# A graph network on one core: the closing barrier of its five programs without GpSimd's drain

### Which function is being tuned?

```python
def _egnn_conv(x, src, dst, edge_attr, W_msg, W_edge, W_root, b):
    msg = x[src] @ W_msg + edge_attr @ W_edge
    agg = jax.ops.segment_max(msg, dst, num_segments=x.shape[0])
    agg = jnp.where(jnp.isneginf(agg), 0.0, agg)
    return agg + x @ W_root + b
...
c1 = jax.nn.leaky_relu(_egnn_conv(X, src, dst, edge_attr, W1_msg, W1_edge, W1_root, b1))
c2 = jax.nn.leaky_relu(_egnn_conv(c1, src, dst, edge_attr, W2_msg, W2_edge, W2_root, b2))
...
x = _layernorm(x + c2, axis=-1)
```

### What was edited?

```diff
-        block = ctx.enter_context(nc.Block())
+        block = ctx.enter_context(nc.Block(no_gpsimd_drain=True))
```

### What did one profiled run look like?

How to read it: one execution, slowest core, us unless ns; L and a number is a source line. 1 busy time by engine, 2 the same in 40 slices (tenths; PEclk the granted TensorE clock), 3 DMA queues, 4 the chain that set the end, 5 groups by cost and what they waited for, 6 DMA issues and landing times.

```text
span 1036.2 us, 22693 instructions
## 1 busy us (share of the span) xinstructions
PE 907.3 (88%) x5835; PEld 646.4 (62%) x5835; DVE 876.1 (85%) x3440; ACT 777.0 (75%) x2114; POOL 770.8 (74%) x793
## 2 busy tenths in 40 slices
PE   4799999999999899899799999999878888888860
PEld 2466666666666566566576766766667666666650
DVE  6899999989998899789888888888889888888880
ACT  3599999999999898799688888888655555555560
POOL 7777777777777777777777777777657777777775
PEclk9899999999999999999899999999989999999995
DMA  7578889888888788878577777777877676667640
GB/s 200 152 208 251 268 233 258 262 234 259 259 245 259 222 230 254 243 203 253 155 231 215 226 208 216 223 210 209 245 223 243 197 206 199 206 202 200 204 124 27
DMA packets 118257, 224.39 MB, mean 217 GB/s; under 512 B 25906, under 2 KB 46002, under 8 KB 118130
## 3 DMA queue, kind: packets, MB, share of 16 engines
q1 hardware_dynamic: 93042, 184.37, 59.1%
q0 software_dynamic: 25088, 38.59, 14.9%
HBM read 135.85 MB, written 87.00 MB: 215 GB/s over the span
## 4 chain that ended last, share of the span: by engine, by line
POOL 50%; issue 22%; ACT 12%; PE 8%; DVE 5%; DMA 2%; ACTq 0%; SPq 0%; POOLq 0%; DVEq 0%
POOL out_rows L475 19%; POOL XG L435 16%; POOL YE L435 15%; ACT YN L715 8%; ACT H L688 2%; DVE ST L879 2%; ACT C L694 1%; PE p_h L496 1%; PE p_c L524 1%; PE p_dst L579 1%; DVE H L855 1%; DMA YE<-in_xrows,dsti 1%; DVE NM L898 1%; PE p_x L504 1%; DMA XA<-agg_src 1%
## 5 line engine op out<-in xcount | busy, mean ns | idle before, releaser
L715 ACT ACTIVATE YN<-Y,NM,RS 128x96 f32<-128x96 f32 x686 | 266.6, 463 | 44.9 <-DVE NM L898 44.9
L435 POOL DMA_INDIRECT XG<-table,aggi x196 | 193.5, 987 | 71.0 <-issue 61.5
L475 POOL DMA_INDIRECT out_rows<-YE,outi x196 | 196.8, 1004 | 64.9 <-issue 58.8
L435 POOL DMA_INDIRECT YE<-in_xrows,dsti x196 | 190.0, 969 | 59.8 <-issue 59.8
L435 POOL DMA_INDIRECT XG<-in_xrows,srci x196 | 188.8, 963 | 60.1 <-issue 59.4
L496 PE MATMUL p_h<-XT,wr 128*96 128x512 f32 x306 | 158.0, 597 | 1.1 <-issue 1.1
L524 PEld LDWEIGHTS p_c<-wr,H 128*128 128x128 f32 x880 | 112.5, 194 | 47.2 <-issue 25.1
L879 DVE BATCH_NORM_STATS2 ST<-Y 128x6 f32<-128x96 f32 x784 | 141.2, 240 | 0.0
L524 PE MATMUL p_c<-wr,H 128*128 128x96 f32 x880 | 117.6, 277 | 11.3 <-DVE C L863 11.3
L929 DVE TENSOR_TENSOR_SCAN SC<-RUN,SC,p_msg 96x512 f32<-96x512 f32 x96 | 122.1, 1272 | 3.2
L762 ACT ACTIVATE HDR<-HD 96x512 f32<-96x512 f32 x49 | 30.8, 628 | 107.6 <-DMA HD<-z_dst 107.6
(11 more groups left out here) (145 smaller groups left out, 2116.3 us busy)
## 6 DMA issues: line engine op xcount, KB each, us to landing
XT<-in_xcols SPq DMA_DIRECT2D x98, 384.0 KB
out_rows<-YN SPq DMA_DIRECT2D x98, 384.0 KB
RUN<-same_run SPq DMA_DIRECT2D x98, 192.0 KB
SB<-in_src_flat SPq DMA_DIRECT2D x49, 256.0 KB
root_src<-RT SPq DMA_DIRECT2D x49, 192.0 KB
table<-ROW SPq DMA_DIRECT2D x49, 192.0 KB
z_dst<-HD SPq DMA_DIRECT2D x49, 192.0 KB
agg_src<-XG SPq DMA_DIRECT2D x49, 192.0 KB, 4.1
```

The lines of the kernel that those rows point to most:

```text
L435: pool.indirect_dma_start(out=to, out_offset=None, in_=rows, in_offset=bass.IndirectOffsetOnAxis(ap=idx, axis=0))\
L475: pool.indirect_dma_start(out=out, out_offset=bass.IndirectOffsetOnAxis(ap=outi[:, t:t + 1], axis=0), in_=YE[:, t, :], in_offset=None).the ...
L715: last = act.activation(YN[:, c % NYN, r, :], Y[:, c % NY, r, :], ACT.Identity, bias=NM[:, c % NLN, r:r + 1], scale=RS[:, c % NLN, r:r + 1])
```

### What were the times without the change?

| what | before |
|---|---|
| median of 3 runs | 1039.2 us (1038.74 to 1041.2) |
| profiled execution, its own time | 1037.99 us |
| its span in the trace | 1036.2 us |
| granted TensorE clock, mean | 0.973 |
| busy: PE, DVE, ACT, POOL | 907.3, 876.1, 777.0, 770.8 us |
| chain that ended last, by engine | POOL 50%, issue 22%, ACT 12%, PE 8% |
| GpSimd's scatters (line 475) | 196, 196.8 us, 1004 ns each |

### What did the forecast say?

GpSimd's queue of scatters was taken to set the end until the last transfer, then GpSimd's closing work. Taking 3.3 us for drains off 1039.2 us gave 1035.9 us, range 1031.8 to 1039.6.

### Faster or slower?

The edit saved 0.78% of the run time.

With the block made without GpSimd's drain the kernel took 1031.4 us (median of 5 runs, 1029.63 to 1034.08) against 1039.2 us before. The ratio is 0.9922, with a 95% interval of 0.9901 to 0.9943: between 5.9 and 10.3 us less. The profiled execution took 1032.45 us, its span 1030.7 us.

A forecast was written before the change was run, and what follows sets the result against it.

The forecast's parts named there:

- Where the change acts: Only after the last scatter, through at 1027.30 us: 8.9 us to the span's end, at most 7.2 us after the data.
- The size of the drain: At the program's end: GpSimd's drain plus the other engines' dropped drains get about 3.3 us of 7.2 us.
- The prediction's own alternative: At the program's end: GpSimd's drain owns nearly all of the 7.2 us stretch, giving about 1032.5 us; no separate chance.
- The reason for the size: In GpSimd's closing drain: it has to clear a queue that has carried 784 indirect transfers; no price per transfer given.
- The counter-argument in the prediction: At GpSimd's closing drain: queue empty after all waits, cost some tenths, time about 1038.7 us; within 0.3% had chance 0.44.
- The other engines' drains: At the closing barrier: drains no longer asked of the other four programs, an undivided part of the 3.3 us saved.
- The way to end slower: Over GpSimd's 784 issues: moved programs' fetches delay its 1.27 us cadence by a few hundredths, about 1043 us; slower had 0.04.

### Why was the prediction wrong: the drain was taken at less than half its size?

**The main cause.** Behind the last scatter GpSimd's drain takes 7.3 us, on the path of everything, and the change removes it. In the trace of the kernel before, its own record lasts 7.25 us; the changed kernel has none. With the drain alone put back by hand, and the new barrier kept, the kernel took 1038.58 us and the kernel before 1039.06 us (ratio 0.9994, 0.9977 to 1.0011). Measured by itself between two memsets, the drain took 7.33 us. From the last scatter's end to the end of the span it was 8.90 us before and is 1.66 us now. The prediction was 1035.9 us with a range of 1031.8 to 1039.6; measured were 1031.4 us, below that range.

**Where the change acts: right, but for one reading.** It was said that all but the end of the span stays and that the end lies wholly on the path. The scatters' median is 969 ns in both kernels, and the gain is 7.24 us of that stretch in the profiled executions. The remaining difference to the 7.8 us of the medians is within the interval of 5.9 to 10.3 us. It was also said that at most 7.2 us come after the data. That was read from a stretch of 2 us, 1027 to 1029, with data somewhere in it; in halves of a microsecond the data stop at about 1028.2 us, so some 8 us come after them, and 7.2 was no upper bound. That it is so near to the drain's 7.25 us is luck: the drain starts at 1028.73 us.

**The size of the drain: this step failed.** Half of those 7.2 us or a little more was left to the last receipt (the semaphore that reports the last data as landed), the barrier and the end. GpSimd's drain, together with what the other engines' drains were thought to cost, got 3.3 us, with no row behind the division. Measured, the drain took 7.3 us, and the three others need 1.66 us together, counted from the scatter's end on GpSimd and not from the last data: 1.28 us for the last receipt and under 0.4 us for the barrier and the end. The prediction's own alternative, that the drain owns nearly all of the stretch, had the right mechanism and gave about 1032.5 us against the measured 1031.4.

The Trainium skill, on the page "DMA: Bandwidth & Descriptors", section "Anatomy of one DMA — SWDGE (gpsimd) path", puts most of a transfer's fixed 2 us down to the write receipt, which the semaphore has to wait for. The runs agree in kind and not in size: with a pause set behind the scatters, GpSimd's wait passed 1.28 us behind the end of its work on the last scatter, and only some 0.4 us of that came behind the last data.

**The reason for the size: right in part, unsized.** It was said that the drain has to clear a queue that has carried 784 transfers. Drains set between two small memsets, with every transfer landed, show what it costs: 0.12 us when no transfer has gone before, 0.45 us behind 4 transfers, 1.43 behind 16, 5.35 behind 64 and 7.96 behind 96, so 0.082 us for each scatter of 128 rows since the last drain. It does not go on so up to 784, where it was 7.33 us. A second drain right behind the first added 0.08 us. The counter-argument in the prediction, that a drain finds an empty queue once everything has been waited for and costs some tenths, falls: every transfer had landed in these measurements, and a pause of 9.77 us ahead of the drain left it at 7.33 us. What the drain does in this time is not shown; it is more than a wait for data to land.

The Trainium skill, on the page "VectorE: DVE Perf Modes", section "The DRAIN you can't avoid", tells of drains of about 12 ns, constant on all five engines, in what the runtime puts ahead of and behind a kernel. The drain that closes GpSimd's program here is the block's own, and that figure can't be carried over to it: it took 7.25 us in the trace before and 7.33 us between two memsets, behind 784 indirect transfers.

**The other engines' drains: a side step that failed.** Part of the 3.3 us was put down to drains that the barrier would no longer ask of the other four. The trace of the changed kernel still has them, with a semaphore instruction behind each, and they are off the path, since ScalarE's last computing instruction starts some 17 us ahead of the last scatter's end. The form of the barrier is worth nothing that the runs could measure.

**The way to end slower: did not come.** No slower issue shows anywhere: GpSimd's cadence is 0.97 us and 0.30 us as before. In the profiled executions the last scatter ended at 1027.30 us before and at 1029.04 us after, but runs of the same code up to that point, with something added only behind it, had it at 1026.09, 1027.51 and 1025.28 us. That is spread between executions.

**What stays open.** Behind all 784 transfers the drain costs what the line gives for 88, and behind the 588 gathers (8.30 us) what it gives for 100. By the line the last 196 scatters alone would cost 16.2 us, so it is not only that gathers count otherwise than scatters. The likeliest reading is that part of what has to be cleared is cleared on the way, but that is argued and not shown. The Trainium skill, on the page "DMA: Bandwidth & Descriptors", section "SWDGE vs HWDGE vs iDMA", says that GpSimd appends its descriptors to rings in a reserved part of SBUF. It would fit that a ring of limited room is cleared as it fills, or when GpSimd sits idle, and that the drain goes through what is left in it. No run here shows this, nor when such clearing happens.

### What carries over to other kernels?

Where GpSimd issues indirect transfers up to the end, its closing drain is a term of its own, after everything has landed: here 0.12 us and 0.082 us for each scatter since the last drain up to 96 of them, and 7.3 to 8.3 us behind 588 and 784 transfers. If every transfer is waited for by semaphores anyway, a barrier of semaphores alone takes that term away. Drains in the middle of such a program cost as much, and the transfer behind one starts some 0.4 us later than usual. And when a stretch in which nothing moves is to be divided without a row, the division is the prediction: look at each part's extreme before settling on half.

### What did the runs show of the hardware that was not expected?

- A drain of GpSimd costs time that grows in a line with the indirect transfers since the last one, up to 96 of them, though all have landed: 0.45, 0.77, 1.43, 1.75, 2.73, 5.35, 6.67 and 7.96 us behind 4, 8, 16, 20, 32, 64, 80 and 96.
- The price does not rise on and on, nor does it stop at a fixed value: 8.30 us behind 588 gathers and 7.33 us behind all 784 transfers, against 7.96 us behind 96.
- With transfers in flight a drain waits for them as well: behind 4 gathers just issued it ended 3.5 us after GpSimd's work on the last of them, against 0.45 us behind 4 scatters that had landed.
- Behind a drain's end GpSimd's next scatter started 0.79 us later in the one case read, where one scatter follows another after 0.30 us.
